# Second LayerNorm normalized by ScalarE into a buffer of its own, gates in smaller steps with two buffers

### Which function is being tuned?

```python
x = x + attn(_layernorm(x), past_kv, W_qkv, gn_weight, gn_bias)        # retention, 16 heads of 64
x = x + ffn(_layernorm(x), Wq, Wkv, Ws, Wd, Wo)

# in ffn (H = 8 heads, E = 5 experts, DH = 64, K = 3)
ss = sigmoid(x @ Ws).reshape(b, t, H, E);  sd = sigmoid(x @ Wd).reshape(b, t, H, E)
ms, md = topk_mask(ss, K), topk_mask(sd, K)
q = einsum('bthed,bthe->bhtd', x @ Wq, sd * md)                        # k, v alike, with ss * ms
out = softmax(q k^T / 8) v
y = einsum('bthem,bthe->btm', out @ Wo, md)
```

### What does the change do?

For both sequences ScalarE now normalizes: it makes -rstd (`nrs`) and -mean x rstd (`nmr`), writes `hi` straight from `xs` with scale and bias, and writes the normalized tile a second time in f32, for `lo`. For the first sequence this second copy goes to `norm0`, a part of the gate buffer of the second sequence, which isn't in use yet, so that `tmp` is free once VectorE has added it; for the second it goes to `tmp` as before. On VectorE the normalization is gone. `gates` is cut into smaller pieces that are made at other steps of a tile, `1 + e` is an addition of a broadcast column, the reciprocal is made in two halves, `gcnt` is bf16, and `ge` has two buffers, so that ScalarE waits for the gates of the window before the last one. The comparisons are written over `ge`, as before.

```diff
+        norm0 = gates_f[1][:, 0:1024]
+        nrs = sb(top, "nrs", [128, 2], F32)
+        nmr = sb(top, "nmr", [128, 2], F32)
-                ge = sb(p3, "ge", [128, 320], F32)
+                ge = [sb(p3, f"ge{i}", [128, 320], F32) for i in range(2)]
                 gs = sb(p3, "gs", [128, 320], F32)
-                gcnt = sb(p3, "gcnt", [128, 320], F32)
-                gcmp = ge
+                gcnt = sb(p3, "gcnt", [128, 320], BF16)
...
# GpSimd, prep
                     g.wait_ge(s["rrl"], 16 * (m + 1))
-                    if m:
+                    if b:
                         g.wait_ge(s["lo"], m)
+                    elif m:
+                        g.wait_ge(s["x1"], m)
                     g.tensor_tensor(out=tmp..., in0=rr..., in1=gnc..., op=OP.mult).then_inc(s["tm"], 1)
...
-                    g.wait_ge(s["hic"], m + 1)
+                    g.wait_ge(s["nrm"], 32 + m + 1)
                     if m:
                         lo_landed(g, m - 1)
-                    g.tensor_tensor(out=lo[:, :], in0=tmp[:, :], in1=hi[m % 2][:, :], op=OP.subtract).then_inc(s["lo"], 1)
+                    g.tensor_tensor(out=lo[:, :], in0=(tmp[:, :] if b else norm0), in1=hi[m % 2][:, :],
+                                    op=OP.subtract).then_inc(s["lo"], 1)
...
# VectorE, gates
                 v.wait_ge(s["lge"], (b * 4 + w + 1) * 4)
-                v.tensor_scalar(out=ge[:, :], in0=ge[:, :], scalar1=1.0, scalar2=None, op0=OP.add).then_inc(s["gc"], 1)
+                if b and w == 0:
+                    v.wait_ge(s["lo"], 16)
+                v.tensor_tensor(out=ge[w % 2][:, :], in0=ge[w % 2][:, :], in1=cols[:, 4:5].to_broadcast([128, 320]),
+                                op=OP.add).then_inc(s["gc"], 1)
                 own()
-                v.reciprocal(out=gs[:, :], in_=ge[:, :])
+                yield
+                v.reciprocal(out=gs[:, 0:160], in_=ge[w % 2][:, 0:160])
+                yield
+                v.reciprocal(out=gs[:, 160:320], in_=ge[w % 2][:, 160:320])
                 v.tensor_copy(out=gcnt..., in_=cols[:, 3:8]...).then_inc(s["gc"], 1)
...
# VectorE, prep: a tile
                     next(gate, None)
                     yield
-                    next(gate, None)
                     if t < NT:
                         ... (xs = xs + tmp)
                     yield
-                    next(gate, None)
                     if t < NT:
                         v.wait_ge(s["x1"], m + 1)
                         stats(n, t)
                     yield
                     next(gate, None)
-                    if t < NT:
-                        v.wait_ge(s["rstd"], n + 1)
-                        v.tensor_scalar(out=tmp[:, :], in0=xs[n % 3][:, :], scalar1=mv[:, 2 * t:2 * t + 1],
-                                        scalar2=rstd[:, t:t + 1], op0=OP.subtract, op1=OP.mult).then_inc(s["nrm"], 1)
-                    yield
-                    if t > NT:
-                        return
-                    if t:
+                    yield
+                    next(gate, None)
+                    if t and t <= NT:
                         next(ring)
                     yield
-                    if t and t % 4 == 0:
+                    if t and t % 4 == 0 and t <= NT:
                         gate = gates(b, t // 4 - 1)
-                        next(gate)
-                    yield
+                    next(gate, None)
+                    yield
+                for _ in gate:
+                    pass
...
# ScalarE, prep
                     if t < NT:
                         inverse_std(n, t)
-                    yield
+                        sc.wait_ge(s["rstd"], n + 1)
+                        sc.activation(out=nrs[:, m % 2:m % 2 + 1], in_=rstd[:, t:t + 1], func=AF.Copy,
+                                      scale=-1.0).then_inc(s["nrs"], 1)
+                        sc.wait_ge(s["nrs"], m + 1)
+                        sc.activation(out=nmr[:, m % 2:m % 2 + 1], in_=mv[:, 2 * t:2 * t + 1], func=AF.Copy,
+                                      scale=nrs[:, m % 2:m % 2 + 1]).then_inc(s["nmr"], 1)
                     yield
                     if t < NT:
-                        sc.wait_ge(s["nrm"], n + 1)
+                        sc.wait_ge(s["nmr"], m + 1)
                         hi_landed(sc, n - 2)
-                        sc.copy(out=hi[n % 2][:, :], in_=tmp[:, :]).then_inc(s["hic"], 1)
+                        sc.activation(out=hi[n % 2][:, :], in_=xs[n % 3][:, :], func=AF.Identity,
+                                      bias=nmr[:, m % 2:m % 2 + 1], scale=rstd[:, t:t + 1]).then_inc(s["hic"], 1)
+                    yield
+                    if t < NT:
+                        if m:
+                            sc.wait_ge(s["lo"], m)
+                        sc.activation(out=(tmp[:, :] if b else norm0), in_=xs[n % 3][:, :], func=AF.Identity,
+                                      bias=nmr[:, m % 2:m % 2 + 1], scale=rstd[:, t:t + 1]).then_inc(s["nrm"], 1)
                     if t:
                         k, ps = next(ring)
                         sc.wait_ge(s["pj"], k)
-                        if (t - 1) % 4 == 0:
-                            sc.wait_ge(s["gat"], b * 4 + (t - 1) // 4)
-                        sc.activation(out=ge[:, ...], in_=ps[:, 0:80], func=AF.Exp, scale=-1.0).then_inc(s["lge"], 1)
+                        w = (t - 1) // 4
+                        if (t - 1) % 4 == 0 and b * 4 + w >= 2:
+                            sc.wait_ge(s["gat"], b * 4 + w - 1)
+                        sc.activation(out=ge[w % 2][:, ...], in_=ps[:, 0:80], func=AF.Exp, scale=-1.0).then_inc(s["lge"], 1)
```

More of the change, by code:

```diff
@@ L996, in gates @@
                 for dl in range(1, EF):
-                    v.tensor_tensor(out=part(gcmp, 0, dl), in0=part(gs, dl, dl), in1=part(gs, 0, dl),
+                    v.tensor_tensor(out=part(ge[w % 2], 0, dl), in0=part(gs, dl, dl), in1=part(gs, 0, dl),
                                     op=OP.is_gt).then_inc(s["gc"], 1)
                     own()
-                    v.tensor_tensor(out=part(gcnt, 0, dl), in0=part(gcnt, 0, dl), in1=part(gcmp, 0, dl),
+                    v.tensor_tensor(out=part(gcnt, 0, dl), in0=part(gcnt, 0, dl), in1=part(ge[w % 2], 0, dl),
                                     op=OP.add).then_inc(s["gc"], 1)
                     own()
-                    v.tensor_tensor(out=part(gcnt, dl, dl), in0=part(gcnt, dl, dl), in1=part(gcmp, 0, dl),
+                    v.tensor_tensor(out=part(gcnt, dl, dl), in0=part(gcnt, dl, dl), in1=part(ge[w % 2], 0, dl),
                                     op=OP.subtract).then_inc(s["gc"], 1)
@@ L1263, in prep @@
                         sc.wait_ge(s["pj"], k)
-                        if (t - 1) % 4 == 0:
-                            sc.wait_ge(s["gat"], b * 4 + (t - 1) // 4)
-                        sc.activation(out=ge[:, (t - 1) % 4 * 80:((t - 1) % 4 + 1) * 80], in_=ps[:, 0:80], func=AF.Exp,
+                        w = (t - 1) // 4
+                        if (t - 1) % 4 == 0 and b * 4 + w >= 2:
+                            sc.wait_ge(s["gat"], b * 4 + w - 1)
+                        sc.activation(out=ge[w % 2][:, (t - 1) % 4 * 80:((t - 1) % 4 + 1) * 80], in_=ps[:, 0:80], func=AF.Exp,
                                       scale=-1.0).then_inc(s["lge"], 1)
```

### What does the profiler show before the change?

One profiled execution on the slowest core, in us unless ns is written; L12 is line 12 of the kernel. 1 busy time (PEld: TensorE's weight loads), 2 busy tenths in 40 slices (PEclk: granted clock), 3 DMA queues, 4 the chain that ended last, 5 costly groups with the idle time before them and its releaser, 6 DMA issues.

```text
span 2007.2 us, 51296 instructions; the slowest of 8 cores (1993.9 to 2007.2 us)
## 1 busy us (share of the span) xinstructions
PE 1772.6 (88%) x18404; PEld 1103.8 (55%) x18404; DVE 1050.3 (52%) x2064; ACT 939.2 (47%) x1693; POOL 885.0 (44%) x1011
## 2 busy tenths in 40 slices
PE   1598989877769999899899999999999999999896
PEld 0365656555446655565555555556555555555454
DVE  3465544676576553645545444576733333333277
ACT  1254445433433115555565554544355455455682
POOL 1112312645643785666566544444444444444200
PEclk9799989888889999999999999999999999999899
DMA  9867794786763354444354322233432122101035
GB/s 168 178 111 115 118 146 65 165 149 141 153 131 59 85 116 88 83 97 104 73 109 78 75 46 44 56 103 115 127 78 35 31 38 36 30 12 31 1 138 179
DMA packets 280985, 186.01 MB, mean 93 GB/s; under 512 B 227042, under 2 KB 255844, under 8 KB 280740
## 3 DMA queue, kind: packets, MB, share of 16 engines
q1 hardware_dynamic: 204436, 137.90, 28.0%
q0 software_dynamic: 76304, 44.83, 17.0%
HBM read 152.01 MB, written 41.94 MB: 97 GB/s over the span
## 4 chain that ended last, share of the span: by engine, by line
PE 63%; DVE 14%; issue 8%; DMA 5%; ACT 4%; POOL 4%; SPq 1%; DVEq 1%; ACTq 0%; POOLq 0%
PE PJ L766 39%; PE U L813 5%; PE PJ L641 4%; PE S L803 4%; PE PJ L650 3%; DVE prod L1071 3%; DVE Mf L934 3%; PE RB L803 2%; DVE st L865 2%; PE PJ L840 2%; ACT P L1313 2%; DMA xs<-x 1%; PE PJ L830 1%; DMA xn<-hi 1%; DVE sd L900 1%
## 5 line engine op out<-in xcount | busy, mean ns | idle before, releaser
L766 PE MATMUL PJ<-wF,xn 128*128 128x512 bf16 (+3 forms) x6144 | 916.4, 302 | 28.9 <-DVE prod L1071 23.3
L766 PEld LDWEIGHTS PJ<-wF,xn 128*128 128x128 bf16 x6144 | 519.2, 99 | 366.7 <-issue 119.1
L1071 DVE TENSOR_TENSOR prod<-PJ,gatesf 128x512 bf16<-128x512 f32 (+3 forms) x768 | 349.2, 486 | 605.0 <-PE PJ L766 601.2
L1313 ACT ACTIVATE P<-S,bias 128x512 bf16<-128x512 f32 x512 | 324.7, 687 | 534.8 <-PE S L803 528.5
L551 POOL TENSOR_TENSOR acc<-prod 128x256 f32<-128x256 bf16 x192 | 134.1, 698 | 491.1 <-DVE prod L1071 490.2
L641 PE MATMUL PJ<-xn,wB 128*128 128x512 bf16 x1024 | 260.8, 407 | 84.6 <-DMA xn<-hi 63.3
L641 PEld LDWEIGHTS PJ<-xn,wB 128*128 128x128 bf16 x1024 | 98.6, 103 | 207.9 <-issue 116.8
L813 PEld LDWEIGHTS U<-va,P 128*128 128x128 bf16 x4096 | 157.7, 99 | 45.7 <-issue 15.1
L1313 ACT ACTIVATE P<-PJ,bias 128x512 bf16<-128x512 f32 x256 | 179.3, 700 | 0.0
L1313 ACT ACTIVATE P<-RB,bias 128x512 bf16<-128x512 f32 x256 | 177.0, 692 | 0.0
L813 PE MATMUL U<-va,P 128*128 128x65 bf16 x4096 | 171.1, 195 | 0.4 <-ACT P L1313 0.4
(11 more groups left out here) (104 smaller groups left out, 2102.7 us busy)
## 6 DMA issues: line engine op xcount, KB each, us to landing
xs<-x SPq DMA_DIRECT2D x64, 512.0 KB, 4.6
wF<-Wkv POOLq DMA_DIRECT2D x16, 1280.0 KB, 10.1
x1d<-xs SPq DMA_DIRECT2D x32, 512.0 KB, 3.7
x1s<-x1d SPq DMA_DIRECT2D x32, 512.0 KB, 3.6
y<-x1s SPq DMA_DIRECT2D x32, 512.0 KB, 2.8
wB<-Wqkv POOLq DMA_DIRECT2D x48, 256.0 KB, 9.0
wF<-Wq POOLq DMA_DIRECT2D x8, 1280.0 KB, 10.7
rd<-rst SPq DMA_DIRECT2D x64, 128.0 KB, 2.3
```

Source lines behind the costliest of these rows:

```text
L766: mm = te.matmul(ps[:, o:o + c1 - c0], xn[b][:, a * T + t * 128:a * T + (t + 1) * 128], wF[kind][:, a * 640 + c0:a * 640 + c1], start=(a = ...
L1071: v.tensor_tensor(out=prod[gc % 3][:, i % 2 * 640 + c0:i % 2 * 640 + c1].rearrange("p (e j) -> p e j", j=64), in0=ps[:, o:o + c1 - c0].rea ...
L1313: sc.activation(out=P[f % 4][hh][:, :], in_=SR[(2 * k + hh) % 4][:, :], func=AF.Exp, bias=bias[:, 2 * (p % 2) + hh:2 * (p % 2) + hh + 1], ...
```

### How long did it take before?

| | |
|---|---|
| median of 3 runs | 2010.78 us (2009.06 to 2013.57) |
| profiled execution, its own time | 2008.73 us |
| its span on the slowest core (cores 1993.9 to 2007.2) | 2007.2 us |
| TensorE matmul busy | 1772.6 us, 88% |
| VectorE busy | 1050.3 us, 52% |
| ScalarE busy | 939.2 us, 47% |
| GpSimd busy | 885.0 us, 44% |

### Did it help?

Change in run time: -0.42%.

Timed beside the kernel before, the changed kernel takes 0.9958 times the time of the kernel before (95% interval 0.9938 to 0.9978), which is 8.4 us of 2010.78, so 2002.3 us. The two profiled executions took 2008.73 and 2000.21 us; the profile after spans 1998.7 us on its slowest core (cores 1985.6 to 1998.7, before 1993.9 to 2007.2). Medians over all runs of the two aren't compared, because many executions of either were disturbed on one die.

A forecast was written before the change was run, and what follows sets the result against it. From about 350 to 620 us no engine is full and engines wait for each other in program order. Half of VectorE's about 20 us was to reach TensorE, about 10 us less in all: 2000 us, range 1978 to 2014.

The forecast's parts named there:

- half of VectorE's 20 us reaches TensorE: First sequence's second LayerNorm beside retention: VectorE loses 13 us normalization and 7.3 us waiting; half reaches TensorE, about 10 us.
- ScalarE's 23 us more stand against an 18 us wait that goes: ScalarE, same stretch: another pass and two tiny operations, 1.5 us a tile, 23 us for 16 tiles, against 18.0 us wait.
- The strongest rival of the prediction: ScalarE's 23 us delay evictions, later lo delays GpSimd's product and VectorE's addition; 10 us reach the end: 2021 us; slower 0.15.
- The ring of tmp gets hardly shorter: GpSimd's product buffer: the next product is still issued behind lo, which comes a pass later; no time given.
- The gates were named: VectorE's gates, in smaller steps, no longer stand ahead of the addition and the statistics ScalarE waits for; no time given.
- For the second sequence a saving is hidden: Second sequence's LayerNorm beside the gated projections: TensorE is nearly always busy, so a saving there is hidden.

### Why was the prediction right in the total and wrong in the place?

Two stretches are spoken of, as means of the eight cores: R, the retention of the second sequence beside the first sequence's second LayerNorm (290.3 us before), and G, the first three attention pairs beside the second sequence's (480.9 us before).

**The main cause of the gain is the new gates (smaller pieces, other places in a tile, two buffers, bf16 counts), and not the normalization taken from VectorE.** With the new gates alone the kernel takes 0.9954 times the time before (0.9935 to 0.9972), with the whole change 0.9958 (0.9938 to 0.9978), and with ScalarE's normalization alone 1.0056 (1.0036 to 1.0076): slower. Which part of the new gates wins how much of the total stays open, as said below. The forecast of 2000 us and the measured 2002.3 us agree because a gain that it gave no price and a loss that it set too low leave, with a gain in a stretch where it expected none, about what it had credited to VectorE's relief. That the total came out is luck.

**The step that failed first: half of VectorE's 20 us reaches TensorE, worth 10 us.** With VectorE's pass cut to 128 of 1024 columns in the kernel before, and nothing put on ScalarE, VectorE's busy time in R fell by 8.2 us and R by 2.7 us: about a third arrives, and roughly so, as 2.7 us is not far above the 1 to 5 us by which the cores of one kernel differ there. The 20 us were 13 us of work and 7.3 us of waiting for `rstd`. With the normalization moved to ScalarE and the gates as before, VectorE's busy time in R fell by 13.9 us (195.4 to 181.5), so the work was sized right; but its waits in R rose from 77.7 to 104.2 us in all, so the 7.3 us were no relief.

**The second: ScalarE's 23 us more stand against an 18 us wait that goes, so they cost little.** ScalarE's passes with scale and bias took 1.247 us, not the cast's 1.06, and in the change its busy time in R rose by 28 us (119.5 to 147.4, means of eight cores). With ScalarE's normalization alone, R is 303.0 us, 12.7 longer, although VectorE is relieved. Two causes were told apart in part. Nearly the same load given to ScalarE with nobody waiting for its result lengthens R by 6.8 us, about half: ScalarE runs in program order, so evictions come later, and VectorE's wait for one of them, `rst`, went from 20.0 to 28.1 us with the added load and to 44.3 us with ScalarE's normalization alone. What is left is 5.9 us, or some 9 us if the 2.7 us of VectorE's relief, which the run with the added load hadn't, are counted. It fits the longer way from `rstd` to `lo`, which grew from 3.71 to 4.58 us a tile, 16 x 0.87 = 14 us in all, of which a part can show. That part wasn't measured by itself, and the run with the added load lengthened the way by 0.32 us too, so the shares are rough.

**The strongest rival of the prediction had this mechanism right in its first half**: ScalarE's load in front of evictions, and `lo`, a pass later, holding up GpSimd's next product and with it VectorE's addition, 2021 us. With ScalarE's normalization alone the kernel took 1.0056 times before, and 1.0056 x 2010.78 = 2022 us. The second half shows only in GpSimd, whose wait ahead of `lo` from 352 to 620 us went from 112.1 to 125.5 us; VectorE's wait for the product stayed (37.8 and 37.9 us). What kept the change from 2022 us was the gates: on top of the moved normalization they shorten R from 303.0 to 288.6 us.

**"The ring of tmp gets hardly shorter" was right**, and it cost more than the forecast knew. `tmp` is the buffer into which GpSimd makes the product. In the change it is free early, but GpSimd issues the next product behind `lo`. With the product ahead of `lo`, and nothing else different, R falls from 288.6 to 280.0 us and the kernel to 0.9932 times the time before (0.9904 to 0.9959; the change's interval overlaps this one). The Trainium skill, Perfetto Trace Analysis, section Optimization Strategy, says that the same gap repeating on the engine that should be full can mean too few buffers for the next tile. Here no engine is full in R, and the added buffer let the product start no earlier until the order of issue was changed as well; the trace then shows the next shortage, 56.3 us of waiting for the load of `rr`, which has one buffer.

**The gates were named, with a reason that holds, but not priced.** The prediction said that their pieces no longer stand ahead of the addition and the statistics that ScalarE waits for, and gave that no time. In R TensorE's waits are 68.5 us in all before and 61.6 with the new gates alone, and two things that it waits for stand behind a gate. The first is `Mb`, an eviction that stands in ScalarE's program behind the wait for these statistics: from the start of one gate to `Mb` it is 22.75 us in the kernel before, 20.13 with the new places, the two buffers and the bf16 counts but a long first piece (addition, reciprocal and filling of the counts together), and 14.51 with the small pieces. TensorE's waits for `Mb` in R are 19.4, 16.0 and 10.9 us in that order (means of eight cores). The second is `sd`, the score tile that VectorE makes right behind the gate's first piece: at that gate 5.64, 5.64 and 2.75 us from its start, and waits in R of 15.2, 21.1 and 13.0 us. The other waits are 3.8 us longer with the new gates alone than before. So with the long first piece `sd` takes back what `Mb` wins, and R is 291.1 us; with the small pieces both waits are shorter, and R is 283.3. In the total time the long piece (0.997, 0.9939 to 1.0001) and the small ones (0.9954, 0.9935 to 0.9972) aren't told apart, as G is 6.8 us shorter with the long one. The two buffers and the bf16 counts weren't run by themselves.

**"For the second sequence a saving is hidden" was wrong.** G fell by 4.2 us in the change. Neither half does it alone: 481.2 us with ScalarE's normalization, 480.2 with the new gates, 476.7 with both; and 473.4 with the new gates and the long first piece. TensorE's waits on `prod`, VectorE's product of the projections and the gates, are in G 17.6 us before and, in that order, 14.4, 15.8, 12.5 and 10.7 (means of eight cores): shortest where G is shortest. TensorE's clock has a part in it: its busy time in G is 451.5 us before at a mean granted clock of 0.983, 449.7 us in the change at 0.988, and 449.5 us at 0.989 with the long first piece (means of eight cores). Why each half alone wins nothing there, and why the small pieces cost in G what they win in R, stays open.

Put together: in R the new gates alone bring 7.0 us and the normalization, added to them, takes 5.3 us back (283.3 to 288.6); in G the two together bring 4.2 us. The normalization on ScalarE thus loses in R about what it returns in G (480.2 to 476.7, 3.5 us), and the change ends where the new gates alone do. The 2.0 us behind G come with the new gates too (733.4 before, 731.7 with them alone, 731.4 in the change).

### What carries over to other kernels?

Where engines run in program order, look in the timeline for what stands in front of the instruction that the critical engine awaits, also by way of a third engine (here VectorE's gate, then the statistics, then ScalarE's eviction), and cut or move that. Then look at every stretch: the small pieces that shortened R by 7.8 us went with a G that was 6.8 us longer. Moving a pass from a half idle engine to another half idle one is no gain by itself (1.0056 times before here): price the evictions that it will stand in front of, and the way through the loop per tile, before the busy times. A spare buffer brought the next product forward here only once the instruction that fills it was issued ahead of the one that waits.

### What did the runs show of the hardware?

VectorE's addition `1 + e` took several times longer while GpSimd worked, and the reciprocal didn't (ns min/median/max). In the kernel before:

```profile
L989 DVE TENSOR_SCALAR ge<-ge x8: 316/799/2269, 422.9 to 1191.7; 128x320 f32<-128x320 f32 x8
L991 DVE RECIPROCAL gs<-ge x8: 2152/2153/2154, 424.1 to 1192.6; 128x320 f32<-128x320 f32 x8
```

The addition took 0.316 us with GpSimd idle and 2.27 us at 551.17 us, beside the first two of these instructions of GpSimd:

```profile
551.13 2.12 POOL L535 TENSOR_TENSOR lo<-tmp,hi 128x1024 bf16<-128x1024 f32 x1 [0.23 <-ACT hi L1260]
553.22 1.23 POOL L499 TENSOR_TENSOR qg<-qB,gq 128x512 bf16<-128x512 bf16 x1
554.42 1.90 POOL L523 TENSOR_TENSOR tmp<-rr,gnc 128x1024 f32<-128x1024 bf16 x1
```

It started 0.04 us behind `lo` and ended 0.19 us behind it. The reciprocal took 2.15 us from 553.54 us on, with GpSimd working beside it for all of its time, and 2.152 to 2.154 us in all eight gates. The Trainium skill, GPSIMD Engine Reference, section 1. Specifications, says that GpSimd shares its interfaces to the SBUF with VectorE and contends with VectorE's instructions that have two SBUF inputs or run in a 2-port mode; the trace agrees on `ge<-ge,cols` of the change, which has two inputs and took from 0.482 us with GpSimd idle to 2.449 us beside it. The addition above has one input and was stretched as well; no row shows in which mode it ran. So the mean time of such a group of VectorE's instructions holds GpSimd's load as well.
